# Attention kernel: the context's normalisation writes SBUF and frees its PSUM bank, and the second rope's end moves behind it on VectorE

### What does this kernel compute?

```python
# x: (2, 1024, 256) float32; 32 query heads of 64, 8 key/value heads (groups)
q, k = rope(q), rope(k)
scores = (q @ k.T + alibi) / sqrt(64)
scores = 30 * tanh(scores / 30)          # capped
probs = softmax(causal(scores))
ctx = probs @ v
x = x + layernorm(ctx @ Wo + bo)
# then a mixture of 8 experts (two best) with a shared expert, and
x = x + layernorm(ffn(layernorm(x)))
```

### Which lines change?

The product now goes to CX in SBUF and signals `sums_read`; TensorE's first unit of a bank waits for that and no longer for the split. The split is a function of its own that reads CX. In pass 1 of every block but the last, the end of the second rope (`rope_parts(i + 1, 1)`) comes after the product of the previous pass's chunk 1, ahead of the output addition and the split; it stood at the end of pass 0.

```diff
--- before.py
+++ after.py
@@ -583,7 +583,7 @@
                 if v in CHUNK_START:
                     m = 4 * n + 2 * p + CHUNK_START[v]
                     if not isinstance(m, int) or m >= 2:
-                        pe.wait_ge(split_done, m - 1)
+                        pe.wait_ge(sums_read, m - 1)
                 for hh, t, s0, w, col in unit_pieces(v):
                     mm = pe.matmul(CTX[s0 // CH][DH * hh:DH * (hh + 1), s0 % CH:s0 % CH + w], VS[b][:, t, :],
                                    PR[:, u % NP, col:col + w], start=v in CHUNK_START, stop=v in CHUNK_END,
@@ -1231,21 +1231,24 @@
                 if not isinstance(m, int) or m >= 1:
                     own.wait()
                 squares = TS.rearrange("p (s j) -> p s j", j=32)
-                dve.transpose(TS, SUM[c]).then_inc(sums_read, 1)
+                own.add(dve.transpose(TS, SUM[c]))
+                own.wait()
+                own.add(dve.reciprocal(squares[:, :, 0], squares[:, :, 0]))
+                own.wait()
+                own.add(dve.transpose(SUM[c].rearrange("p (s j) -> p s j", j=32), squares[:, :, 0:1].broadcast_to([P, CH // 32, 32])))
+
+            def normalise(m, c):
+
+                own.wait()
+                dve.wait_ge(ctx_read, m + 1)
+                dve.tensor_tensor(CX[:, c, :], CX[:, c, :], SUM[c], ALU.mult).then_inc(sums_read, 1)
+
+            def split_context(m, c):
+
                 dve.wait_ge(sums_read, m + 1)
-                own.add(dve.reciprocal(squares[:, :, 0], squares[:, :, 0]))
-                own.wait()
-                own.add(dve.transpose(SUM[c].rearrange("p (s j) -> p s j", j=32), squares[:, :, 0:1].broadcast_to([P, CH // 32, 32])))
-
-            def normalise(m, c):
-
-                own.wait()
-                dve.wait_ge(ctx_read, m + 1)
-                own.add(dve.tensor_tensor(SUM[c], CX[:, c, :], SUM[c], ALU.mult))
-                own.wait()
                 if not isinstance(m, int) or m >= 2:
                     dve.wait_ge(y_done, m - 1)
-                src = SUM[c].rearrange("p (t s) -> p t s", t=TPC)
+                src = CX[:, c, :].rearrange("p (t s) -> p t s", t=TPC)
                 own.add(dve.tensor_copy(CTh[c][:], src))
                 own.wait()
                 dve.tensor_tensor(CTl[c][:], src, CTh[c][:].bitcast(F32), ALU.subtract).then_inc(split_done, 1)
@@ -1370,14 +1373,18 @@
                     more = not (last and b == B - 1)
                     for p in range(2):
                         m = 4 * n + 2 * p
+                        i = NPROJ + 2 * n + 2
                         early = not more
                         before = not (first and b == 0 and p == 0)
                         if early and p == 1:
                             new_x_stats(0)
                         if before:
                             inverse_sums(m - 1, 1)
+                            normalise(m - 1, 1)
+                            if more and p == 1:
+                                rope_parts(i + 1, 1)
                             add_out(m - 2, b if p == 1 else 1 - b, 0)
-                            normalise(m - 1, 1)
+                            split_context(m - 1, 1)
                         else:
                             dve.wait_ge(rope_done, NPRE)
                             dve.wait_ge(ks1_stored, 16)
@@ -1391,12 +1398,15 @@
                                 for half in range(2):
                                     new_x_norm(0, half)
                             normalise(m, 0)
+                            split_context(m, 0)
                         elif p == 0:
                             if before:
                                 add_out(m - 1, 1 - b, 1)
                             normalise(m, 0)
+                            split_context(m, 0)
                         else:
                             normalise(m, 0)
+                            split_context(m, 0)
                         if early and p == 0:
                             attention_norm(0, 0)
                             attention_norm(0, 1)
@@ -1404,7 +1414,6 @@
                         if early and p == 1:
                             for i in range(HB // 2):
                                 transposed(NB // 2 + i, SD[:, i % 2, :])
-                        i = NPROJ + 2 * n + 2
                         diagonal_sums(n, p, 0)
                         if more and p == 0:
                             rope_products(i, 0, [(rope_done, i)])
@@ -1417,7 +1426,6 @@
                         diagonal_sums(n, p, 2)
                         if more and p == 0:
                             rope_products(i + 1, 1, [(rope_done, i + 1)])
-                            rope_parts(i + 1, 1)
                         if early and p == 1:
                             router_read(0, SD[:, 0, :])
 
@@ -1433,6 +1441,7 @@
             inverse_sums(M - 1, 1)
             two_best(0)
             normalise(M - 1, 1)
+            split_context(M - 1, 1)
             add_out(M - 2, 1, 0)
             weigh(0)
             add_out(M - 1, 1, 1)
```

More of the change, by code:

```diff
@@ L1233, in inverse_sums @@
                 squares = TS.rearrange("p (s j) -> p s j", j=32)
-                dve.transpose(TS, SUM[c]).then_inc(sums_read, 1)
-                dve.wait_ge(sums_read, m + 1)
+                own.add(dve.transpose(TS, SUM[c]))
+                own.wait()
                 own.add(dve.reciprocal(squares[:, :, 0], squares[:, :, 0]))
@@ L1243, in normalise @@
                 dve.wait_ge(ctx_read, m + 1)
-                own.add(dve.tensor_tensor(SUM[c], CX[:, c, :], SUM[c], ALU.mult))
-                own.wait()
+                dve.tensor_tensor(CX[:, c, :], CX[:, c, :], SUM[c], ALU.mult).then_inc(sums_read, 1)
+            def split_context(m, c):
+                dve.wait_ge(sums_read, m + 1)
                 if not isinstance(m, int) or m >= 2:
                     dve.wait_ge(y_done, m - 1)
-                src = SUM[c].rearrange("p (t s) -> p t s", t=TPC)
+                src = CX[:, c, :].rearrange("p (t s) -> p t s", t=TPC)
                 own.add(dve.tensor_copy(CTh[c][:], src))
```

### What does the profiler show before the change?

How to read it: one execution, slowest core, us unless ns; L and a number is a source line. 1 busy time by engine, 2 the same in 40 slices (tenths; PEclk the granted TensorE clock), 3 DMA queues, 4 the chain that set the end, 5 groups by cost and what they waited for, 6 DMA issues and landing times.

```text
span 1414.9 us, 20726 instructions
## 1 busy us (share of the span) xinstructions
PE 1253.3 (89%) x6448; PEld 857.2 (61%) x6448; DVE 882.5 (62%) x1378; ACT 763.1 (54%) x976; POOL 619.1 (44%) x550
## 2 busy tenths in 40 slices
PE   5988988989898898989889898988967899999997
PEld 4745655556565555656455564645534687888886
DVE  7737667475765746576574756657577956555554
ACT  4465656646565665656656565665662544333343
POOL 2465556545564664556465455655641340000000
PEclk9998999899998998999999998999988899999998
DMA  4682250423315042341513234152301220000000
GB/s 159 228 277 62 66 127 16 112 45 82 85 41 127 19 108 44 82 93 34 127 37 89 50 76 100 27 120 45 105 0 55 77 68 1 16 1 15 0 15 15
DMA packets 56518, 100.68 MB, mean 71 GB/s; under 512 B 25449, under 2 KB 31977, under 8 KB 56073
## 3 DMA queue, kind: packets, MB, share of 16 engines
q1 hardware_dynamic: 56475, 100.14, 27.6%
HBM read 34.89 MB, written 14.81 MB: 35 GB/s over the span
## 4 chain that ended last, share of the span: by engine, by line
PE 61%; DVE 23%; issue 10%; SPq 2%; ACT 1%; DMA 1%; POOL 1%; DVEq 0%; ACTq 0%; POOLq 0%
PE PS L457 21%; PE PS L588 15%; PE PS L569 7%; PE PS L570 6%; PE PS L723 6%; PE PS L604 4%; DVE ts L1181 3%; DVE ST L1196 3%; DVE EO L1188 2%; DVE CTh L1249 2%; DVE CTl L1251 2%; DVE EO L1180 2%; DVE PS L1244 2%; DVE EO L1187 1%; DVE sumf L1263 1%
## 5 line engine op out<-in xcount | busy, mean ns | idle before, releaser
L878 ACT ACTIVATE PR<-PS 128x1024 f32<-128x1024 f32 (+1 forms) x320 | 299.8, 937 | 392.0 <-PE PS L570 386.5
L588 PE MATMUL PS<-PR,VS 128*64 128x512 f32 (+3 forms) x1536 | 308.1, 523 | 95.4 <-DVE CTl L1251 94.6
L898 ACT ACTIVATE PR<-PR 128x1024 f32<-128x1024 f32 (+1 forms) x320 | 311.7, 974 | 0.0
L569 PE MATMUL PS<-QSa,KKa 128*128 128x512 f32 (+3 forms) x768 | 279.3, 374 | 7.5 <-ACT PR L878 6.6
L570 PE MATMUL PS<-QSb,KKb 68*128 68x512 f32 (+3 forms) x768 | 268.7, 366 | 0.0
L588 PEld LDWEIGHTS PS<-PR,VS 128*64 128x64 f32 x1536 | 102.1, 143 | 260.9 <-issue 217.1
L1038 POOL TENSOR_SCALAR_AFFINE_SELECT PR<-PR 128x256 f32<-128x256 f32 x256 | 134.4, 538 | 254.6 <-ACT PR L898 254.5
L1234 DVE STREAM_TRANSPOSE EO<-PS 128x512 f32<-128x512 f32 x64 | 45.8, 715 | 259.8 <-PE PS L604 259.8
L569 PEld LDWEIGHTS PS<-QSa,KKa 128*128 128x128 f32 x768 | 156.3, 203 | 83.6 <-issue 42.6
L1047 POOL TENSOR_TENSOR sumf<-sumf,PR 128x1024 f32<-128x1024 f32 x64 | 151.6, 2368 | 94.3 <-ACT PR L898 86.3
L457 PE MATMUL PS<-XTh,WF 128*128 (+1 forms) x528 | 181.3, 404 | 4.0 <-DVE yacc L1452 2.0
(11 more groups left out here) (138 smaller groups left out, 2122.8 us busy)
## 6 DMA issues: line engine op xcount, KB each, us to landing
QSa<-ST SPq DMA_DIRECT2D x256, 128.0 KB, 2.4
QSb<-ST SPq DMA_DIRECT2D x128, 128.0 KB, 2.5
KKa<-ks_scratch SPq DMA_DIRECT2D x64, 128.0 KB
WFr<-in_wf SPq DMA_DIRECT2D x17, 384.0 KB, 3.1
ks_scratch<-ST SPq DMA_DIRECT2D x6, 1024.0 KB, 4.2
v_scratch<-V SPq DMA_DIRECT2D x2, 2048.0 KB, 7.8
KKb<-ks_scratch SPq DMA_DIRECT2D x32, 128.0 KB
VS<-v_scratch SPq DMA_DIRECT2D x16, 256.0 KB, 3.3
```

Source lines behind the costliest of these rows:

```text
L569: pe.matmul(dst, KKa[b][:, keys], QSa[:, 2 * p + hh, q], start=True, stop=False)
L588: mm = pe.matmul(CTX[s0 // CH][DH * hh:DH * (hh + 1), s0 % CH:s0 % CH + w], VS[b][:, t, :], PR[:, u % NP, col:col + w], start=v in CHUNK_S ...
L878: act.activation(PR[:, u % NP, 0:w], SC[:, u % 2, 0:w], ACT.Tanh, scale=1.0 / (CAP * DH ** 0.5)).then_inc(tanh_done, 1)
L898: act.activation(PR[:, u % NP, 0:w], PR[:, u % NP, 0:w], ACT.Exp, scale=CAP).then_inc(exp_done, 1)
```

### What were the times without the change?

| what | value |
|---|---|
| time, median of 3 | 1414.55 us (1412.37 to 1420.05) |
| profiled execution: time, span | 1416.66 us, 1414.9 us |
| TensorE busy, mean granted clock | 1253.3 us (89%), 0.938 |
| VectorE, ScalarE, GpSimd busy | 882.5, 763.1, 619.1 us |
| chain that ended last: TensorE, VectorE | 61%, 23% |
| one block's pass 1, chunk c=1: transposition L1234, reciprocal L1236, transposition L1238, product L1244 | 0.71, 0.26, 0.73, 0.68 us |
| the two split steps L1249, L1251 there | 0.69, 0.69 us |
| second rope of the block: L1187, L1188, L1196, L1198 | 0.69, 1.23, 1.66, 1.23 us |
| first rope of the same block, same lines | 0.68, 0.68, 0.79, 1.30 us |
| output product L1280 (add_out) | 1.20 us |
| context matmuls L588 of unit 3: that block's pass 1, its stall ahead | 1.98 us for 4, at 618.90 |
| issue of a query move to landing | 2.2 to 2.5 us |

### What was expected?

TensorE was taken to bound the attention, with its wait for the bank as the regular stall. A block gains likeliest near 2.2 us, 33 us over 15 blocks plus 2 us in the last: 1380 us, range 1355 to 1402.

### What happened to the run time?

New time over old: 0.9636, so faster.

The changed kernel takes 1364.11 us (median of 4 runs, 1362.46 to 1364.87) against 1413.55 us for the kernel before (median of 4 as well); the ratio is 0.9636 with a 95% interval of 0.9608 to 0.9664. It is 49.4 us faster, nearer the fast end of the forecast range of 1355 to 1402 us than its middle of 1380.

A forecast was written before the change was run, and what follows sets the result against it.

The forecast's parts named there:

- Both stalls for the bank go: TensorE's waits before a bank's first unit, about 5.16 us in pass 1 and 1.10 us in pass 0, both vanish.
- Most is given back, as TensorE waits 4 to 5 us for the query moves: At the next block's unit 0, TensorE waits some 4 to 5 us for the DMA, giving back most of the gain.
- 620.3 against 624.7 to 626: Next block's unit 0: TensorE arrives near 620.3 us; the first half's last query move lands at 624.7 to 626.
- The sum: Per block: 1.2 to 2.5 us plus 1.1, less up to 1.8 for clock: 0.5 to 3.6, likeliest near 2.2.
- The rope's end: Second rope's four steps behind the product in pass 1: 3.5 to 4.8 us from 611.5, ending at 615.1 to 616.3.
- 1.2 to 2.5 had been forecast: Gain per block at the next block's unit 0: 627.18 less 624.7 to 626 gives 1.2 to 2.5 us.
- The clock's cost in the kernel before: Behind the long bank stall the clock stands at 0.50 for 3.3 us; the work takes about 1.8 us more.
- up to 1.8: Behind the new stall on the query moves, the halved clock costs up to 1.8 us a block.
- Slower, if the rope behind the product runs into GpSimd's sums: Rope's end exceeds 4.8 us, moves land after 627.2, clock lost too: 1 us a block, 1430 us; slower 0.05.

### Why was the prediction right in its mechanism and low on the gain?

**The main cause.** The gain comes from giving the bank back sooner: the product is written to SBUF and frees the bank itself, ahead of the output addition and the split. With that part alone, and the rope's end left at the end of pass 0, the kernel took 1361.4 us; the full change took 1364.1 us and the kernel before 1413.6. The wait for the bank was 94.6 us over the span (5.16 us in pass 1 and 1.10 us in pass 0 of a block); with the product alone it is 40.7 us (2.71 us in pass 1 of 15 blocks), and with the full change it is gone. The stretches at half clock behind the stall did not get shorter with the product alone (6.3 us in the mean, before and then), so what it gained, 3.55 us a block, is the stall alone.

That part does two things, and no run takes them apart. Two places of the kernel before, in pass 1 and in the pass 0 behind it:

```profile
615.50 1.20 DVE L1280 TENSOR_TENSOR yacc<-PS,yacc 128x1024 f32<-128x1024 f32 x1
616.62 0.68 DVE L1244 TENSOR_TENSOR PS<-CX,PS 128x512 f32<-128x512 f32 x1
...
618.07 0.69 DVE L1251 TENSOR_TENSOR CTl<-PS,CTh 128x512 fp32r<-128x512 f32 x1
...
641.34 1.23 DVE L1280 TENSOR_TENSOR yacc<-PS,yacc 128x1024 f32<-128x1024 f32 x1 [1.57 <-PE PS L457]
642.48 0.69 DVE L1244 TENSOR_TENSOR PS<-CX,PS 128x512 f32<-128x512 f32 x1
```

In pass 1 the product began 2.79 us after the transposition at 613.83, and 1.80 us after it with the product alone (410.98 less 409.18 in that trace): about 1.0 us of the 2.45 is the new order, product before output addition, which needs no product in SBUF. The other 1.45 us are the two split steps, for which the bank no longer waits. In pass 0 either would have been enough: TensorE came for the bank at 643.75 us; the product was through at 643.17, and without the output addition ahead of it, which itself had to wait for TensorE, the split would have been through near 641.9. So the order alone is worth some 2.1 us of the 3.55 a block by these rows, an estimate that no run tests.

Moving the rope's end as well only exchanges that 2.71 us for a stall of 4.1 us on the landing of the next block's queries. TensorE stands longer then, but it loses less to its clock. Over two blocks TensorE is idle for 6.5 us and busy for 109.9 us with the product alone, and 9.3 and 106.7 us with the full change; the two blocks take 116.4 and 116.0 us.

**"Both stalls for the bank go": right.** No wait of TensorE's context matmuls for VectorE is left in the changed kernel's trace. But the prediction put the end of the long one down to the rope's steps moving away from ahead of the inversion, and never priced the two parts apart; that one of them alone makes the whole gain is not in it.

**"Most is given back, as TensorE waits 4 to 5 us for the query moves": right, and it is what sets the block now.** The trace shows 4.02 to 4.24 us in 14 of the 15 blocks. (The times in the forecast, 620.3 against 624.7 to 626, would give 4.4 to 5.7 us; TensorE came at 620.2 on that clock and went on at 624.3, as the rope was through sooner; see the sum below.) With 4 of the 12 issues of that half left out, so that two heads' queries keep stale low parts, the changed kernel took 1306.7 us with a stall of 1.4 us; the same cut made to the kernel with the product alone changed nothing (1362.2 against 1361.4 us). So the moves hold the full change and not the other.

**The sum: two terms mis-sized.** A block was forecast to gain 0.5 to 3.6 us, likeliest 2.2. From first stall to last the 14 blocks between take 61.46 us before and 58.01 us after, so a block gained 3.45 us, and 15 of them 52 us, as the spans show (1414.9 and 1362.8 us).

- The rope's end was taken at 3.5 to 4.8 us and took 3.28 us (583.66 to 586.94). At its old place two of its four steps ran beside GpSimd's sums and took 1.23 and 1.66 us; at the new one they took 0.68 and 0.69. TensorE reached the next block's scores 18.19 us after the rope's products before (627.18 less 608.99) and 15.36 us after them now (596.71 less 581.35): 2.83 us less, where 1.2 to 2.5 had been forecast.
- The clock's cost in the kernel before was read from one block, 3.3 us at half clock and 1.8 us lost. That block was among the mildest of the 15: the clock rose 3.7 us behind its stall, and up to 9.1 us behind others, though all of these stalls were 5.16 us. The mean is 6.3 us at half clock, which costs 3.1 us, so 1.3 us more than in the block that was read was to be won there. In the changed kernel the mean is 3.6 us at half clock, a loss of 1.8 us, the forecast's "up to 1.8".
- Together, 2.83 + 1.1 (pass 0) + 1.3 - 1.8 = 3.4 us a block, against 3.45 measured.

**"Slower, if the rope behind the product runs into GpSimd's sums": it did not happen here, by a hair, but the mechanism is real.** In the changed kernel the rope's last subtraction ended 0.08 us before GpSimd's 2.4 us sum began. Nothing in the forecast says that it would fall on this side, so that part is luck. In a kernel in which the split stood ahead of the rope's end (and the product stayed in PSUM), the subtraction began at 439.41 us, 0.14 us after that sum, took 3.34 us instead of 1.23, and the kernel took 1447.7 us. Making GpSimd's sum wait for the rope brought it to 1414.9 us, the time of before. The Trainium skill, "SBUF — State Buffer", section "SBUF: two separate sides", says that VectorE and GpSimd share a pair of ports, which a VectorE instruction with two SBUF inputs and a GpSimd instruction that reads SBUF cannot use together, and that whichever starts first holds it for its whole instruction. By that rule, the trace agrees: the sum ended at 441.67 us and the subtraction at 442.75, its remaining 1.08 us being near its own length.

### What carries over to other kernels?

When a stall goes, look at once for the next thing the engine will come for, and work out when that is ready on the same clock: here the next block's queries took back 4.1 of the 5.16 us. Before two parts of a change are put in together, ask what each leaves as the limit, and whether a part is itself two changes; here one of them made the whole gain, and the other only changed which stall remained. Read the cost of a stall's low clock from all of its instances, as equal stalls were followed by 3.7 to 9.1 us at half clock.

### What did the runs show of the hardware?

- **A shorter stall loses the clock as well.** After the 2.71 us stall with the product alone the granted clock fell to half in 14 of 15 blocks, in most of them 0.6 to 1.6 us behind the end of the stall and for 6.8 us. After stalls of about 1.4 us, in the changed kernel with fewer moves, it fell in 8 of 15 blocks, for 3.4 us; after 1.10 us, in pass 0 of the kernel before, in none. A window behind a 2.71 us stall, columns as before:

```profile
413.60:418.00 4.40, 4.40 (x15) 3.21 (x15) 2.29 (x2) 3.20 (x4) 2.27 (x2) 0.50 0.93 202
```

  The Trainium skill, "TensorE: Matmul & The Clock Gate", section "Part 1: The HAM clock gate (the "warmup" mystery)", says that the clock has two levels, 1.2 and 2.4 GHz, and that which one is granted hangs on how busy the engine has lately been. The two levels agree with this trace (0.50 and 1.00).
- **The source of VectorE's operands decides whom it collides with.** The split's subtraction took 0.691 us on average with one of its two sources in PSUM and 1.260 us with both in SBUF, though the shape is the same. The groups by line, before and after:

```profile
L1251 DVE TENSOR_TENSOR CTl<-PS,CTh 128x512 fp32r<-128x512 f32 x64 | 44.2, 691 | 2.2
```

```profile
L1254 DVE TENSOR_TENSOR CTl<-CX,CTh 128x512 fp32r<-128x512 f32 x64 | 80.6, 1260 | 2.2
```

  With the source in PSUM all 64 took 0.690 to 0.693 us, also the one at 618.07 us, which ran beside a GpSimd sum (617.21 to 619.55). With both in SBUF it took 0.78 us in one place and 2.77 us in another, 0.15 us behind the start of a GpSimd sum; with the product alone, where other VectorE work meets the sums, its mean is 0.754 us. VectorE became 29 us busier by the change (882.5 to 911.1 us), and the lines of the split, 4% of the chain that ended last before (2% each), are not among its leading lines after.
- **A wait can speed a kernel up.** Holding GpSimd's sum back until VectorE's subtraction was through took 33 us off a kernel of 1447.7 us.
